# A Winograd convolution behind a group norm: one ScalarE copy for both images' products of a stage, with casts, sums and one average placed anew

## The edit

The copies of chains X and Y of one stage, one instruction each, become one instruction over both PSUM banks, behind the Y products. TensorE's X products of the next stage wait for this joint copy, and so does everything that waited for either. On ScalarE the centring, the sums, squares and casts get new places behind the joint copies, and on TensorE the second average goes from between the X and the Y products of stage 2 to behind the Y products.

```diff
--- before.py
+++ after.py
@@ -210,7 +210,7 @@
 
         stacked = [[sem(f"stacked{p}{i}") for i in (0, 1)] for p in (0, 1)]
         products = sem("products")
-        copied = [sem("copied_x"), sem("copied_y"), sem("copied_r")]
+        copied = {AB_Y: sem("copied_images"), R: sem("copied_r")}
         halved = sem("halved")
         rowed = [sem("rowed_paired"), sem("rowed_single")]
         finished = [sem("finished_paired"), sem("finished_single")]
@@ -420,7 +420,7 @@
                                 pe.wait_ge(stacked[j % 2][1], STACK_INC * (2 * n + j // 2 + 1))
                         if k == 0:
                             pe.wait_ge(weights_ready, stage + 1)
-                        pe.wait_ge(copied[AB_X], STAGES * k + stage + 1)
+                        pe.wait_ge(copied[AB_Y], STAGES * k + stage + 1)
                         if k == 0 and stage == 0:
                             paired(stage, AB_X, j, slice(0, 1), True)
                             pe.wait_ge(low_ready[B], k + 1)
@@ -430,10 +430,9 @@
                             paired(stage, AB_X, j, slice(0, 2), stage == 0).then_inc(products, 1)
                         if (j, stage) == (2, 0) and not last:
                             average(n + 1, 0)
+                        paired(stage, AB_Y, j, slice(0, 2), stage == 0).then_inc(products, 1)
                         if (j, stage) == (2, 2) and not last:
                             average(n + 1, 1)
-                        pe.wait_ge(copied[AB_Y], STAGES * k + stage + 1)
-                        paired(stage, AB_Y, j, slice(0, 2), stage == 0).then_inc(products, 1)
                         pe.wait_ge(copied[R], STAGES * k + stage + 1)
                         single(stage, j).then_inc(products, 1)
 
@@ -530,9 +529,9 @@
                 else:
                     act.wait_ge(rowed[slot // 2], k + 1)
                 if slot != R:
-                    nc.scalar.mul(prod[:, stage, slot, 0:2 * n * W].rearrange("p (t c) -> p t c", c=W),
-                                  ps[:, slot, 0:2 * n * WP].rearrange("p (t c) -> p t c", c=WP)[:, :, 0:W],
-                                  unscale[:, 0:1]).then_inc(copied[slot], 1)
+                    sums = ps[:, 0:CHAINS, 0:2 * n * WP].rearrange("p b (t c) -> p b t c", c=WP)
+                    nc.scalar.mul(prod[:, stage, :, 0:2 * n * W].rearrange("p b (t c) -> p b t c", c=W),
+                                  sums[:, :, :, 0:W], unscale[:, 0:1]).then_inc(copied[AB_Y], 1)
                 else:
                     sums = ps[:, R_BANK:R_BANK + CHAINS, 0:n * WP].rearrange("p b (t c) -> p b t c", c=WP)
                     nc.scalar.mul(prod_r[:, stage, :, 0:n * W].rearrange("p b (t c) -> p b t c", c=W),
@@ -575,40 +574,37 @@
                             if jn == 0:
                                 act.wait_ge(rstd_ready, p + 1)
                             high_rest(k + 1, (par_n, jn))
-                        copy_stage(0, k, AB_X, j)
+                        copy_stage(0, k, AB_Y, j)
                         if stats == 1:
                             sum_x(p, p_par, B, m + par, 2)
                         if stats == 2:
                             sum_squares(p, p_par, B, 8)
-                        copy_stage(0, k, AB_Y, j)
-                        if stats == 2:
-                            centre(p, p_par)
                         copy_stage(0, k, R, j)
                         if ahead:
                             high(k + 1, A, par_n, jn)
                         if stats == 2:
-                            sum_squares(p, p_par, R, 9)
-                            split_spreads(p)
-                        copy_stage(1, k, AB_X, j)
+                            centre(p, p_par)
+                        copy_stage(1, k, AB_Y, j)
+                        if ahead and j != 1:
+                            high(k + 1, B, par_n, jn)
                         if stats == 1:
                             sum_x(p, p_par, R, m + par, 4)
                             split_means(p)
-                        copy_stage(1, k, AB_Y, j)
-                        if ahead and j == 0:
+                        if stats == 2:
+                            sum_squares(p, p_par, R, 9)
+                            split_spreads(p)
+                        copy_stage(1, k, R, j)
+                        if ahead and j == 1:
                             high(k + 1, B, par_n, jn)
-                        copy_stage(1, k, R, j)
-                        if ahead and j:
-                            high(k + 1, B, par_n, jn)
-                        copy_stage(2, k, AB_X, j)
-                        if stats == 2:
-                            deviation(p)
-                        if stats == 1:
-                            sum_squares(p, p_par, A, 7)
                         copy_stage(2, k, AB_Y, j)
                         if j == 0:
                             high_rest(k + 2, second)
                         if stats == 0:
                             sum_x(p, p_par, A, m + par, 0)
+                        if stats == 1:
+                            sum_squares(p, p_par, A, 7)
+                        if stats == 2:
+                            deviation(p)
                         copy_stage(2, k, R, j)
 
             for m in range(PAIRS // 2):
@@ -767,8 +763,8 @@
             nc.vector.memset(split_mean[:], 0.0).then_inc(cleared, 1)
             nc.vector.memset(split_spread[:], 0.0).then_inc(cleared, 1)
 
-            for t in (A, B, R):
-                dve.sem_inc(copied[t], 1)
+            for slot in (AB_Y, R):
+                dve.sem_inc(copied[slot], 1)
             for unit in (PAIRED, SINGLE):
                 dve.sem_inc(rowed[unit], 1)
             dve.sem_inc(halved, 2)
```

## What the kernel has to compute

```python
def _gn(v, G=32, eps=1e-5):
    g = v.reshape(B_, G, C_ // G, H_, W_)
    m = jnp.mean(g, axis=(2, 3, 4), keepdims=True)
    s = jnp.var(g, axis=(2, 3, 4), keepdims=True)
    return ((g - m) / jnp.sqrt(s + eps)).reshape(v.shape)

def reference(x, L0_conv_weight, L0_conv_bias):
    # x (32, 192, 56, 56) f32, weight (192, 192 * 9), bias (192,)
    # 3x3 convolution, padding 1, stride 1
    x = x + _L0_conv_ref(_gn(x), L0_conv_weight, L0_conv_bias)
    return x
```

## The kernel as it stood

| | |
|---|---|
| time, median of 3 | 1450.61 us (1449.59 to 1452.68) |
| the profiled execution | 1456.09 us, span 1454.3 us |
| PE busy | 1387.1 us (95%) |
| DVE busy | 1345.8 us (93%) |
| ACT busy | 916.3 us (63%) |
| POOL busy | 121.8 us (8%) |
| granted TensorE clock | 0.999 |
| chain that ended last | PE 69%, DVE 11%, ACT 6%, DMA 6% |

### Profiler output for the unedited kernel

How to read it: one execution, slowest core, us unless ns; L and a number is a source line. 1 busy time by engine, 2 the same in 40 slices (tenths; PEclk the granted TensorE clock), 3 DMA queues, 4 the chain that set the end, 5 groups by cost and what they waited for, 6 DMA issues and landing times.

```text
span 1454.3 us, 50004 instructions
## 1 busy us (share of the span) xinstructions
PE 1387.1 (95%) x21804; PEld 1114.7 (77%) x21804; DVE 1345.8 (93%) x2420; ACT 916.3 (63%) x1538; POOL 121.8 (8%) x133
## 2 busy tenths in 40 slices
PE   1499999999999999999999999999999999999997
PEld 0387777777777888877888777888888778888887
DVE  6998999999999999989999899999999999999994
ACT  6276584856749486673947649485674947658342
POOL 1020020200002010020101001010010101002000
PEclk9999999999999999999999999999999999999999
DMA  6364848557385654838557384755838566483542
GB/s 190 111 168 124 229 112 234 141 147 220 94 244 136 185 168 131 242 86 247 149 167 190 98 238 129 201 162 137 238 85 250 142 176 172 123 241 100 136 127 78
DMA packets 85085, 238.00 MB, mean 164 GB/s; under 512 B 14720, under 2 KB 14848, under 8 KB 78720
## 3 DMA queue, kind: packets, MB, share of 16 engines
q1 hardware_dynamic: 84864, 234.79, 58.0%
HBM read 79.17 MB, written 77.07 MB: 107 GB/s over the span
## 4 chain that ended last, share of the span: by engine, by line
PE 69%; DVE 11%; ACT 6%; DMA 6%; POOL 3%; issue 2%; SPq 2%; DVEq 0%; ACTq 0%; POOLq 0%
PE ps L373 45%; PE ps L390 23%; ACT unread L452 3%; DMA out<-xt 3%; DMA xt<-x 2%; DVE diff L683 2%; DVE va L718 1%; DVE xt L758 1%; POOL pieces L634 1%; DVE vr L718 1%; DVE v L707 1%; POOL pieces L636 1%; ACT va L521 1%; DVE v L705 1%; DMA st<-vr 1%
## 5 line engine op out<-in xcount | busy, mean ns | idle before, releaser
L373 PE MATMUL ps<-va,ua 128*64 128x454 f16 (+2 forms) x6930 | 655.3, 333 | 17.4 <-DVE va L718 15.8
L373 PEld LDWEIGHTS ps<-va,ua 128*64 128x64 f16 x6930 | 406.6, 110 | 166.3 <-DVE va L718 16.3
L533 ACT ACTIVATE prod<-ps,unscale 128x336 f32<-128x336 f32 (+1 forms) x384 | 221.5, 583 | 238.7 <-PE ps L373 234.6
L390 PE MATMUL ps<-va,ua 128*64 128x227 f16 (+1 forms) x6912 | 363.3, 249 | 0.5 <-ACT prod_r L538 0.4
L390 PEld LDWEIGHTS ps<-va,ua 128*64 128x64 f16 x6912 | 315.9, 110 | 21.0 <-ACT prod_r L538 1.2
L373 PE MATMUL ps<-st,ur 128*64 128x454 f16 (+2 forms) x2310 | 262.5, 332 | 0.0
L718 DVE SCALAR_TENSOR_TENSOR va<-v,rstd,va 128x1008 f16<-128x1008 f32 (+1 forms) x128 | 184.6, 1442 | 35.6 <-ACT va L521 35.6
L538 ACT ACTIVATE prod_r<-ps,unscale 128x448 f32<-128x448 f32 (+1 forms) x192 | 112.3, 585 | 165.6 <-PE ps L390 164.9
L521 ACT ACTIVATE va<-v,rstd 128x1008 f16<-128x1008 f32 (+1 forms) x128 | 162.6, 1270 | 45.5 <-DVE v L711 44.6
L683 DVE TENSOR_TENSOR diff<-xt 128x896 f32<-128x896 f32 (+1 forms) x192 | 186.5, 971 | 0.2
L758 DVE SCALAR_TENSOR_TENSOR xt<-part,biases,xt 128x1792 f32<-128x1792 f32 (+3 forms) x128 | 184.6, 1442 | 0.1
(11 more groups left out here) (88 smaller groups left out, 1291.9 us busy)
## 6 DMA issues: line engine op xcount, KB each, us to landing
xt<-x SPq DMA_DIRECT2D x32, 1232.0 KB, 9.2
st<-vr SPq DMA_DIRECT2D x192, 171.1 KB, 3.4
out<-xt SPq DMA_DIRECT2D x64, 448.0 KB, 5.0
st<-vr SPq DMA_DIRECT2D x192, 128.4 KB, 3.5
out<-xt SPq DMA_DIRECT2D x64, 336.0 KB, 4.7
xt<-x SPq DMA_DIRECT2D x32, 616.0 KB, 13.0
out<-xt SPq DMA_DIRECT2D x64, 224.0 KB, 2.9
st<-vr SPq DMA_DIRECT2D x64, 171.0 KB, 4.1
```

What stands on the lines that cost most here:

```text
L373: mm = nc.tensor.matmul(to(side), lhs[:, side * REST:(side + 1) * REST], rows_, start=(start and i == 0), stop=(i == TERMS - 1), skip_grou ...
L390: mm = nc.tensor.matmul(ps[i * REST:(i + 1) * REST, R_BANK + chain, 0:n * WP - 1], lhs[:, P:CH], rows_, start=(stage == 0 and i_term == 0) ...
L533: nc.scalar.mul(prod[:, stage, slot, 0:2 * n * W].rearrange("p (t c) -> p t c", c=W), ps[:, slot, 0:2 * n * WP].rearrange("p (t c) -> p t ...
```

## A guess before measuring

The prediction took TensorE as the bound, busy 897 of 900 us, and summed 1450.6 us + 34 us of waits at the second average - 14 us of gains = 1470.6, about 1470 us. Range 1442 to 1496 us.

## Timing with the edit

New time over old: 1.0143, so slower.

The changed kernel takes 1472.56 us (median of 4, 1472.03 to 1472.67) against 1451.64 us before (median of 4, 1449.59 to 1452.88): ratio 1.0143, interval 1.0127 to 1.0159. It is slower by 20.9 us. The profiled spans are 1470.8 us and 1454.3 us.

What follows compares the result with a forecast made beforehand.

Steps and rivals of the forecast that it cites:

- TensorE is the bound, and cheaper copies are no gain in themselves: Steady stretch: TensorE is busy 897 of 900 us; ScalarE has 315 us idle, so its copies are no limit.
- The joint copies fit behind the Y products: Each stage: a joint copy, at most 1.26 us, mostly ends within the next products (2.0 or 2.7 us); tenths of waiting.
- TensorE would wait 2.3 us per pair at the second average, 34 us, since GpSimd would be slowed by VectorE: Stage 2, third step: spreads end 819.7, average at 821.5; GpSimd's pieces come late beside busy VectorE; 2.3 us, 15 times.
- The late copies of R cost tenths that vanish in the rounding: Copies of R behind the joint copies: a few tenths of a microsecond per pair, inside the rounding.
- Some 10 us come back from the mean's average, and 14 us with the end: Mean's average: TensorE's wait may vanish as VectorE pauses there, some 10 us; with less at the end, 14 us.
- The sum: Whole kernel: 1450.6 + 34 - 14 = 1470.6 us, about 1470; chance of slower 0.55.

## Review

### Why the time came out as forecast and the account of it did not

The main cause of the measured 20.9 us: VectorE comes 1.1 us later out of the third of the four steps of each pair, and in the fourth step a cast hands that on to TensorE. In the third step two results that VectorE needs now come late from ScalarE. A cast and the squares and spreads of the last 64 channels (R) now stand between the joint copy of stage 1 and the copy of R, where the squares and spreads were ahead of the copies of X and Y; VectorE waits 2.74 us for the copy of R, 42.1 us in all. The deviation of the next pair's groups now stands behind the joint copy of stage 2, 3.1 us later against TensorE than before, and is ready 0.04 us before VectorE asks for it. In the fourth step the cast of image B, for which ScalarE waits 4.62 us on VectorE, now stands ahead of a copy of R, so TensorE waits 1.2 us for that copy in most pairs (1.6 us at most), 19.4 us in all.

Either of the two late results is enough to hold VectorE. With the squares of R put behind the copy, so that the copy was early, VectorE waited 42.1 us for the deviation and the time was 1472.4 us. With the average and the deviation early and the copy of R late, VectorE came to its reciprocal 8.0 us after the start of the stage's X products, as in the changed kernel, and not 7.0 us as before the change. With both early (and most squares of R left out) the time was 1451.0 us, where the same kernel with the deviation late took 1474.0 us. With the cast of B alone put back behind the copy of R the changed kernel took 1465.7 us. The joint copy is not the cause: in the kernel before, with two single copies, the early cast and the late deviation alone took the time to 1468.4 us, 16.9 us above the kernel before; the cast alone made 3.3 us.

The forecast was 1470 us, between 1442 and 1496, and the time was 1472.56 us. That they agree so closely is luck, as the steps show:

- **TensorE is the bound, and cheaper copies are no gain in themselves.** Right. TensorE was busy 897 of 900 us before; ScalarE lost 37.6 us of work, and the kernel became slower.
- **The joint copies fit behind the Y products.** Right: TensorE has no new wait at the X products. A joint copy takes 1.01 us at 4 tiles, under the bound of 1.26 us that the forecast took from two single copies. Made as two instructions in the same place the kernel took 1476.8 us, so the instruction saves 4.2 us there.
- **TensorE would wait 2.3 us per pair at the second average, 34 us, since GpSimd would be slowed by VectorE.** Wrong; this was the main term. The time of the split spreads was forecast well: they ended 2.0 us before the average (738.48 of 740.46 us), where 1.8 us were forecast. But the forecast had VectorE released by the copy of R too early: that copy comes just behind the spreads, VectorE waited for it until 739.17 us, and GpSimd ran three of its four instructions beside an idle VectorE, at 0.19 to 0.20 us each, and the fourth in 0.51 us. The pieces were there 0.6 us ahead, and no second average waited. Where the squares were put behind the copy of R, VectorE and GpSimd did meet: the first piece took 0.55 us, and the average waited 0.66 us, 9.7 us over the kernel.
- **The late copies of R cost tenths that vanish in the rounding.** Wrong; here the loss lies. The forecast looked only at TensorE and left out VectorE, which waited 42.1 us for the copy in the third step or, with that copy early, 42.1 us for the deviation. And it priced no cast that waits on VectorE ahead of a copy: 4.62 us of idle ScalarE, of which 1.22 us reach TensorE.
- **Some 10 us come back from the mean's average, and 14 us with the end.** Too large. Of TensorE's 26.9 us of waits at the averages, 22.0 us, not 15.3 us, lie at the start in both kernels. The rest is four waits of 1.24 us and not one per pair; these 4.9 us were gone after the change. The term was 14 and measured 4.9. Even that is of one execution: with only the cast of B moved in the kernel before, the trace had none of the four waits either.
- **The sum.** 34 us for a cause that did not occur and 14 us of gain came near 19.4 us for another cause and 4.9 us of gain: 14.5 us by waits, 16.5 us by spans, 20.9 us by times (the profiled execution before was 4.5 us above its median). The forecast of the time holds; its mechanism doesn't.

VectorE beside GpSimd: before the change one of GpSimd's 4-element instructions took up to 3.98 us, and 0.19 to 0.20 us where VectorE stood. A slow one in the kernel before:

```profile
795.12 3.96 POOL L634 CAST pieces<-remain 128x4 bf16<-128x4 f32 x1
```

GpSimd's busy time fell from 121.8 to 50.6 us when VectorE's pauses came to lie beside it. The Trainium skill, page "SBUF — State Buffer", section "SBUF: two separate sides", has it that a VectorE instruction with two inputs in SBUF contends with GpSimd's reads for a port pair that the one which starts first holds for the whole instruction. The trace agrees in kind. Its waits are longer than one instruction, though: 3.96 us where no VectorE instruction in the stretch took over 1.62 us. That the pair is what they waited for was not tried by itself.

What stays open is how the 20.9 us divide between the late copy of R in the third step and the late deviation. With that copy early and the deviation late the time was 1472.4 us; the copy late and the deviation early made VectorE as late, but put a new wait of 2.05 us per pair at the average (1489.3 us), so its time says nothing on the share. That a kernel with joint copies and all the squares of R can reach 1451 us is not shown either.

### What to carry to other kernels

When several copies on one in-order engine are joined, everything that stood between them moves behind the last operand's producer, also the work that another engine waits for: follow each such small result to its consumer before counting the saved instruction. An engine that is 93% busy and not the bound could not be made late for free here; see how much it is ahead of the bound at each hand-over (here 1.6 us before, 0.7 us after), and never put a wait on it ahead of a copy that frees the bound's buffers. When a wait is taken away and the time doesn't move, look for the same number of microseconds at the next wait of the same engine: here VectorE's 42.1 us went from the copy of R to the deviation.

### What was not expected of the hardware

- One ScalarE instruction over two PSUM banks, 128x896, takes 1.01 us, and two of 128x448 take 0.63 us each; 128x672 takes 0.82 us against 0.53 us for 128x336. Two single ones straight behind each other take 1.16 us and 0.97 us together (in the run with the joint copy as two instructions), so the joint one saves 0.15 us of ScalarE.
- GpSimd's instructions on 4 elements per partition took from 0.19 to 3.98 us, by what VectorE did beside them.
